# Four graph layers in one launch: layer 0 with one sum per block and rows made 1024 columns at a time, layer 1's adjacency loaded ahead of its values, layer 2's last keys among its scores

## The chip, the cores and the metric

One core of a Trainium2 chip runs one program. The metric is the device time of one execution in microseconds; for the kernel before it is 2761.85 us, the median of three runs (2760.64 to 2762.16). Lower is better.

## The reference, cut to what matters

`x` is 3327 x 256, `adj` 3327 x 3327 and sparse. Four graph networks follow each other, each fed by `h = relu(layernorm(x))` and added to `x`:

```python
def _L0(cur, incidence_m):
    mask = incidence_m > 0
    head = mask.astype(incidence_m.dtype)
    head = head / maximum(sqrt(sum(head * head, axis=-1, keepdims=True)), 1e-12)
    inc = incidence_m + head
    return (inc @ cur) / sum(inc, axis=-1, keepdims=True)
# _L1: adj @ x for two gates; attention exp(-leaky(s_left + s_right)) where adj != 0; x_a = attn @ h; x_b = adj @ (x @ W)
# _L2: softmax(q @ k.T / 16 + adj + adj) @ v, with q, k, v = x @ Wq.T + bq, ...
# _L3: two layers of softmax(Wh @ Ws.T) * adj @ Wh
h = relu(layernorm(x)); x = x + _L0(h, adj)
h = relu(layernorm(x)); x = x + _L1(h, adj, adj, ...)
h = relu(layernorm(x)); x = x + _L2(h, adj, adj, ...)
h = relu(layernorm(x)); x = x + _L3(h, adj, W_stack)
```

## The kernel before, in words

Rows are padded to 26 blocks of 128. The program calls its stages layers 0, 1, 2, 3 and 4 (3 and 4 are the two of `_L3`). Each engine has its own instruction list, written out by hand, and semaphores join the lists; every engine works through its list in order. Wherever a product has to be more exact than one pass in `fp32r` gives, an operand is held as a high part and a low part (high: a copy to `fp32r` by ScalarE; low: the value less that copy, by VectorE or GpSimd), and the product is high x high + low x high + high x low.

**Layer 0** goes block by block (`layer0(half, k)` in every engine's list), a block being 128 rows of `adj`, in 7 chunks of 512 columns (the last has 256). For a block, GpSimd makes the masks of chunks 0 to 3 (`mask`, L2178), ScalarE those of 4 to 6 and all counts (`count`, L1245 and L1254), VectorE adds the counts (`degree_count`, L1717), GpSimd takes the root, VectorE the inverse (`inverse_norm`, L1724, L1725) and the rows `mask * s + adj` with their sum (`incidence`, L1730), chunk by chunk; that is done four chunks ahead of the product. TensorE transposes a chunk two chunks ahead (`turn_row`, L811), ScalarE makes its high part (`hi_part`, L1210), VectorE its low part (`lo_part`, L1645), and TensorE multiplies (`multiply`, L821, L824): 512 columns hold high x high and high x low beside each other, 256 more add low x high to the first half. Of the block before, ScalarE copies the second half of the sums (`side_copy`, L1219, chunk 0), VectorE adds the halves (`epilogue0_sums`, L1742, chunk 1), scales them, adds the base and takes the variance (`epilogue0`, L1750 to L1658, chunk 2), GpSimd takes its power (`norm0`, L2158), VectorE normalises (`epilogue_h`, L1663 and L1664, chunk 3), TensorE turns the features (`turn_h`, L833, chunk 5), ScalarE copies them out (`ht_copy`, chunk 6). `row`, `row_in`, the sum bank, `new_x` and `new_h` exist twice. SP issues all loads and stores in order (`slot`).

**From layer 0 to layer 1** SP waits for layer 0's last product, loads the features of pieces of blocks (`load_h_piece`, `load_ht_piece`), stores the last block, waits for its stores, loads the last piece, and then issues the first four pairs of adjacency tiles (`load_adj_1`, L742). Layer 1 goes through 9 groups (eight of 3 blocks, one of 2) x 13 pairs of blocks; each pair takes a tile of `adj` transposed, its high part (`adj_hi_part`, L1336) and low part (`adj_lo_part`, L2205), the logit and its exponential (L1328), and twelve products each for type sum and attention (`multiply_1`, L922 to L926).

**From layer 1 to layer 2** TensorE makes the keys, two units for each of 9 groups (`prep`, L1036), out of layer 1's features staged on chip; ScalarE makes the high part (L1434), VectorE the low part (L1955). Between the groups' units stand the pieces of layer 1's last group (`ONE_TAIL_PE`, `_ACT`, `_DVE`): mix after group 1, attention after 2, the features' transposes (`turn_h_1`, L977) after 7, with ScalarE's normalisation (L1369) after 5 and copy (L1376) after 7. The last group's features reach the stage by a store and a load; after its keys SP loads the first query's features (`load_ht(2, 0)` into `ht_g`) and three adjacency tiles. `attend(n)` starts with `query(n, 0)` (L1048, high L1456, low L1966), then scores of pair q (`scores`, L1066 to L1068) run 18 steps (LEAD) ahead of the products of pair p (`multiply`, L1105 to L1109). The score banks are three, taken in turn; VectorE empties them (L1988) and keeps the maximum (L2013).

Of the kernel before, what the change touches and what calls it, by code (L numbers as in the profile page):

```python
# [20 lines left out]
P = 128  # L21
D = 256
# [77 lines left out]
def each(value):  # L100
# [6 lines left out]
    "value_in": each(16), "value_hi": each(GROUPS), "value_lo": each(GROUPS), "ht_in": each(16 * GROUPS),  # L107
# [130 lines left out]
def graph_layers(nc, x, adj, adj_t, adj_t_end, eye, low_pad, w_sa, a_sa, w_gcnb, b_gcnb, gate_w, gate_b, w_q, w_k, w_v, b_q, b_k,  # L238
                 b_v, w_stack, w_stack_t, out):
    with ExitStack() as ctx:  # L240
# [76 lines left out]
        one_sb("above_rows", [P, 2 * D])  # L317
        logit = one_sb("logit", [P, 2, 2, MAXW])
        att = one_sb("att", [P, 2, 2, MAXW])
        type_t = one_sb("type_t", [P, DC, MAXW])  # L320
        att_t = one_sb("att_t", [P, DC, MAXW])
        att_sum = one_sb("att_sum", [P, MAXW])
        mixed = one_sb("mixed", [P, 3, D])
        x_1 = one_sb("x_1", [P, 3, D])
        h_1 = one_sb("h_1", [P, 3, D])
        hto_1 = one_sb("hto_1", [P, 3, DC, P])
# [48 lines left out]
        def st(k, a, w=1):  # L375
# [10 lines left out]
            "side_done", "sums_read")}  # L386
# [5 lines left out]
        features = ["h_done", "h_turned", "h_out"]  # L392
# [38 lines left out]
        def prep_bank(unit):  # L431
            return ps[:, 5 + unit % 3, :]
# [28 lines left out]
        def staged(g):  # L461

            if g < GROUPS - 2:
                return stage_2[:, g]
            part = left_row[:, (g - GROUPS + 2) * 2 * MAXW:(g - GROUPS + 3) * 2 * MAXW]
            return part.rearrange("p (b c n) -> p b c n", c=DC, n=P)
# [28 lines left out]

        UNIT0 = [DC * g for g in range(GROUPS)]
# [19 lines left out]
        def _(sp):  # L516
# [30 lines left out]

            def layer_loads(n, base_from, stores, freed_by, per, freed_after):
# [25 lines left out]
                def slot(half, k):  # L574
# [18 lines left out]
                if n == 0:  # L593

                    sp.wait_ge(s["multiplied"], steps * NB)
                    load_h_piece(0)
                    load_h_piece(1)
                if n == 0:

                    sp.wait_ge(s["turned"], steps * NB)  # L600
                    stored_until(PIECES[3])
                    load_ht_piece(2)
                if n == 0:
                    load_h_piece(2)
# [84 lines left out]
            def attend(n):  # L689
                s = layers[n]  # L690
                if n == 2:
                    sp.wait_ge(*s.at("prep_mm", UNITS))
                    load_ht(n, 0)
                for t in range(ADJ_RING):
                    load_adj_t(n, t)
                for p in range(-LEAD, PAIRS):
# [17 lines left out]
                    if p >= 0 and step == STEPS - 2:  # L714
                        wait_past(sp, *s.at("stored", 16 * STORES[n] * g))
                        load_base(n, g)
# [23 lines left out]
            def load_adj_1(t):  # L740
# [1663 lines left out]
```

## Time and profile before

| | |
|---|---|
| profiled execution | 2760.79 us, span 2758.9 us, 43119 instructions |
| PE, PEld | 2587.9 us (94%), 2454.3 us (89%) |
| DVE, ACT, POOL | 1982.2 (72%), 1531.7 (56%), 2001.0 (73%) |
| mean granted TensorE clock | 0.991 |
| layer 0's products | 47.0 to 415.3 us |
| layer 1's products | 442.6 to 1002.4 us |
| layer 2's first scores | 1050.25 us |

PE is TensorE's matmul, PEld its weight load (overlapped), DVE VectorE, ACT ScalarE, POOL GpSimd, SP the queue that issues DMAs. L12 is line 12 of the kernel. A timeline row has start and duration in us, engine, line, operation, output<-inputs, partitions x elements, count, and in brackets the idle time ahead of it on its engine with what ended it. Matmul durations overlap: the distance of starts is the pace.

### The profile page before, as it was taken

What the parts mean: (1) busy time and instruction counts of PE and PEld (TensorE: products, weight loads), DVE (VectorE), ACT (ScalarE), POOL (GpSimd) and SP (SyncE); (2) the same over time, 40 slices, a digit from 0 to 9 for tenths busy, and PEclk for the clock granted to TensorE, in tenths of its full rate; (3) what the DMA queues carried; (4) which work ended last, traced back from release to release, by engine and by line L of the source; (5) the groups of instructions that cost most, each with busy time, mean ns of one, the idle gap of its engine ahead of it and who ended that gap; (6) DMA issues with size and microseconds to landing.
All of it is one profiled execution on the core that took longest, in us unless ns stands there. A gap on an engine that the chain in (4) does not pass through costs nothing. (4 is left out here: it accounts for less than half of the span.)

```text
span 2758.9 us, 43119 instructions
## 1 busy us (share of the span) xinstructions
PE 2587.9 (94%) x14928; PEld 2454.3 (89%) x14928; DVE 1982.2 (72%) x3721; ACT 1531.7 (56%) x2760; POOL 2001.0 (73%) x1315
## 2 busy tenths in 40 slices
PE   3889997999999987999999999999999899999997
PEld 3777777999999976999999989999999889999997
DVE  7888885777777766677777656666667666666666
ACT  4666764566666642344444465555556555555554
POOL 4555545778887843887788877777778777787887
PEclk9999998999999999999999999999999999999999
DMA  5444544333333335333333432333334533333333
GB/s 177 142 156 163 163 136 156 94 104 104 104 108 120 104 109 189 94 109 110 115 109 104 142 117 86 114 104 104 104 102 129 170 106 109 105 115 111 100 108 108
DMA packets 198618, 331.09 MB, mean 120 GB/s; under 512 B 14464, under 2 KB 138240, under 8 KB 195072
## 3 DMA queue, kind: packets, MB, share of 16 engines
q1 hardware_dynamic: 194496, 324.40, 37.4%
q10 hardware_dynamic: 3904, 3.93, 0.5%
q8 instruction: 119, 1.95, 0.3%
q14 instruction: 99, 0.81, 0.1%
HBM read 286.86 MB, written 41.42 MB: 119 GB/s over the span
## 5 line engine op out<-in xcount | busy, mean ns | idle before, releaser
L2253 POOL TENSOR_TENSOR wts_lo<-ring,wts_hi 128x768 fp32r<-128x768 f32 (+1 forms) x351 | 631.5, 1800 | 289.8 <-ACT wts_hi L1512 288.7
L2261 POOL TENSOR_TENSOR ring<-ring,top_m 128x768 f32<-128x768 f32 (+1 forms) x321 | 586.2, 1826 | 43.4 <-ACT top_m L1499 43.4
L1105 PE MATMUL ps<-wts_hi,values 128*128 128x384 f32 (+1 forms) x1404 | 487.5, 347 | 29.8 <-POOL wts_lo L2253 26.8
L1512 ACT ACTIVATE wts_hi<-ring 128x768 fp32r<-128x768 f32 (+1 forms) x351 | 288.0, 821 | 384.9 <-PE ps L1109 373.6
L1066 PE MATMUL ps<-q_hi,keys 128*128 128x384 f32 (+1 forms) x1404 | 478.6, 341 | 12.1 <-DVE ring L1988 5.7
L1107 PE MATMUL ps<-wts_lo,values 128*128 128x384 f32 (+1 forms) x1404 | 467.8, 333 | 0.0
L1109 PE MATMUL ps<-wts_hi,values 128*128 128x384 f32 (+1 forms) x1404 | 467.7, 333 | 0.0
L1067 PE MATMUL ps<-q_lo,keys 128*128 128x384 f32 (+1 forms) x1404 | 467.1, 333 | 0.0
L1068 PE MATMUL ps<-q_hi,keys 128*128 128x384 f32 (+1 forms) x1404 | 466.9, 333 | 0.0
L2013 DVE TENSOR_TENSOR ps<-ps,ring 128x384 f32<-128x384 f32 (+1 forms) x648 | 355.1, 548 | 57.8 <-ACT ring L1474 23.6
L2040 DVE TENSOR_TENSOR ring<-ps,adj_ring 128x768 f32<-128x768 f32 (+1 forms) x234 | 216.3, 924 | 152.7 <-ACT ps L1487 152.0
L1474 ACT ACTIVATE ring<-ps 128x384 f32<-128x384 f32 (+1 forms) x450 | 214.4, 478 | 190.1 <-PE ps L1068 189.9
L1105 PEld LDWEIGHTS ps<-wts_hi,values 128*128 128x128 f32 x1404 | 264.8, 189 | 44.2 <-POOL wts_lo L2253 25.5
L1066 PEld LDWEIGHTS ps<-q_hi,keys 128*128 128x128 f32 x1404 | 264.5, 188 | 18.7 <-DVE ring L1988 8.3
L1107 PEld LDWEIGHTS ps<-wts_lo,values 128*128 128x128 f32 x1404 | 265.0, 189 | 5.3
L2205 POOL TENSOR_TENSOR adj_lo<-adj,adj_hi 128x768 fp32r<-128x768 f32 (+1 forms) x117 | 208.5, 1782 | 79.5 <-ACT adj_hi L1336 78.4
L1067 PEld LDWEIGHTS ps<-q_lo,keys 128*128 128x128 f32 x1404 | 264.6, 188 | 0.3
L1109 PEld LDWEIGHTS ps<-wts_hi,values 128*128 128x128 f32 x1404 | 264.7, 189 | 0.0
L1068 PEld LDWEIGHTS ps<-q_hi,keys 128*128 128x128 f32 x1404 | 264.1, 188 | 0.0
L2212 POOL TENSOR_TENSOR att_lo<-att,att_hi 128x768 fp32r<-128x768 f32 (+1 forms) x117 | 217.5, 1859 | 41.9 <-DVE att L1836 41.8
L1487 ACT ACTIVATE ps<-ring 128x768 f32<-128x768 f32 (+1 forms) x234 | 184.3, 788 | 33.2 <-DVE acc L2061 19.8
L821 PE MATMUL ps<-values,turned_hi 128*128 128x512 f32 x520 | 198.7, 416 | 0.1
(190 smaller groups left out, 5755.5 us busy)
## 6 DMA issues: line engine op xcount, KB each, us to landing
adj_ring<-in_adj_t SPq DMA_DIRECT2D x312, 384.0 KB, 3.1
adj<-in_adj_t SPq DMA_DIRECT2D x104, 384.0 KB, 3.1
row_in<-in_adj SPq DMA_DIRECT2D x26, 1024.0 KB, 5.2
row_in<-in_adj SPq DMA_DIRECT2D x26, 640.0 KB, 4.0
adj_ring<-in_adj_t_end SPq DMA_DIRECT2D x39, 256.0 KB, 3.1
ht_g<-ht_mid SPq DMA_DIRECT2D x24, 384.0 KB, 4.5
ht_mid<-hto_g SPq DMA_DIRECT2D x16, 384.0 KB, 4.7
keys<-ht_mid SPq DMA_DIRECT2D x32, 192.0 KB, 3.9
```

The source lines that it names most:

```text
L1066: pe.matmul(bank, keys[:, i, 0, of_j], q_hi[:, i, 0:GW[g]], start=(i == 0), stop=False)
L1067: pe.matmul(bank, keys[:, i, 0, of_j], q_lo[:, i, 0:GW[g]], start=False, stop=False)
L1068: mm = pe.matmul(bank, keys[:, i, 1, of_j], q_hi[:, i, 0:GW[g]], start=False, stop=(i == DC - 1))
L1105: pe.matmul(bank, values[:, jb, 0, of_d], hi[:, u, 0:wide], start=(jb == 0), stop=False, skip_group_check=True)
L1107: pe.matmul(bank, values[:, jb, 0, of_d], lo[:, u, 0:wide], start=False, stop=False, skip_group_check=True)
L1109: mm = pe.matmul(bank, values[:, jb, 1, of_d], hi[:, u, 0:wide], start=False, stop=(jb == NB - 1), skip_group_check=True)
L1512: act.activation(wts_hi[:, t % 2, :, 0:GW[t // STEPS]], slot_of(t), ACT.Copy).then_inc(s["hi_done"], 1)
L2013: dve.tensor_tensor(so_far, so_far, scores, ALU.max).then_inc(s["top"], 1)
L2040: dve.tensor_tensor(slot_of(t), e_ps[:, :, 0:GW[t // STEPS]], adj_ring[:, t % ADJ_RING, :, 0:GW[t // STEPS]], ALU.mult)\
L2212: nc.gpsimd.tensor_tensor(att_lo[:, t % 2, :, 0:wide], att[:, t % 2, :, 0:wide], att_hi[:, t % 2, :, 0:wide].bitcast(F32), ALU.subtract)\
L2253: nc.gpsimd.tensor_tensor(wts_lo[:, t % 2, :, 0:wide], slot_of(t), wts_hi[:, t % 2, :, 0:wide].bitcast(F32), ALU.subtract)\
L2261: nc.gpsimd.tensor_tensor(slot_of(t), slot_of(t), top_m[:, None, 0:GW[g]].broadcast_to((P, 2, GW[g])), ALU.subtract).then_inc(s["subbed"], 1)
```

## The change

- Layer 0's product: three multiplies of 256 columns for each 128 columns of `adj`, all into one sum of 256 columns, instead of one of 512 and one of 256. `side_copy`, the addition of the halves and the semaphore `side_done` go.
- `incidence` works at even chunks only, on two chunks (1024 columns; the last alone has 256), and then counts both as ready.
- The normalisation of layer 0 is one ScalarE instruction (`normalised_0`, at chunk 4) with a shift that VectorE makes in one column (`shift_0`, at chunk 3).
- Two pairs of layer 1's adjacency are loaded once layer 0's rows are ready, the third ahead of the third piece of features, the fourth where all four stood. The transposed features of the third piece are loaded in the last block's slot.
- Layer 2: adjacency tiles 0 to 2 are issued ahead of layer 1's last store; the first query reads group 0's staged features; the keys of the last group are made at pair 4 of the scores, from a stage of their own (`stage_end`); the transposes and copies of layer 1's last group stand after group 6's keys.

```diff
...
-                    pe.matmul(bank, turned_hi[j][:, i * P:(i + 1) * P],
-                              vals[:, jb, :, :].rearrange("p s d -> p (s d)"),
-                              start=(jb == 0), stop=False, skip_group_check=True)
+                    for part in range(2):
+                        pe.matmul(bank[:, 0:D], turned_hi[j][:, i * P:(i + 1) * P], vals[:, jb, part, :],
+                                  start=(jb == 0 and part == 0), stop=False, skip_group_check=True)
                     mm = pe.matmul(bank[:, 0:D], turned_lo[j][:, i * P:(i + 1) * P], vals[:, jb, 0, :],
                                    start=False, stop=(jb == NB - 1), skip_group_check=True)
...
-            def side_copy(s, half, k):
+            def normalised_0(s, half, k):
                 b = 2 * half + k
-                act.wait_ge(s["multiplied"], NCH * (b + 1))
-                wait_past(act, s["sums_read"], b - 1 + s["block0"])
-                act.activation(side[k][:], sum_ps[k][:, D:2 * D], ACT.Copy).then_inc(s["side_done"], 1)
+                act.wait_ge(s["shift"], b + 1)
+                wait_past(act, s["stored"][k], 16 * 3 * half)
+                act.activation(new_h[k][:], new_x[k][:], ACT.Relu, bias=st(k, 19), scale=st(k, 13))\
+                   .then_inc(s["h_done"], 1)
...
-                        if c == 0:
-                            side_copy(s, *previous(half, k))
+                        if c == 4:
+                            normalised_0(s, *previous(half, k))
                         if c == 6:
                             ht_copy(s, *previous(half, k))
...
-                w = width(c)
+                if c % 2:
+                    return
+                w = width(c) + (width(c + 1) if c + 1 < NCH else 0)
                 dve.scalar_tensor_tensor(out=row[k][:, cols(c, w)], in0=row[k][:, cols(c, w)], scalar=st(k, 16),
                                          in1=row_in[k][:, cols(c, w)], op0=ALU.mult, op1=ALU.add,
-                                         accum_out=part[k][:, 1, c:c + 1]).then_inc(s["ready"], 1)
+                                         accum_out=part[k][:, 1, c // 2:c // 2 + 1])\
+                   .then_inc(s["ready"], min(2, NCH - c))
...
+                dve.scalar_tensor_tensor(out=new_x[k][:], in0=sum_ps[k][:, 0:D], scalar=st(k, 18), in1=base[k][:],
+                                         op0=ALU.mult, op1=ALU.add).then_inc(s["sums_read"], 1)
...
+            def shift_0(s, half, k):
+                dve.wait_ge(s["rstd"], 2 * half + k + 1)
+                dve.tensor_scalar(st(k, 19), st(k, 10), st(k, 13), -1.0, ALU.mult, ALU.mult).then_inc(s["shift"], 1)
...
-                        sp.wait_ge(s["turned"], steps * (NB - 1))
                         stored_until(PIECES[2])
                         load_ht_piece(0)
                         load_ht_piece(1)
+                        stored_until(PIECES[3])
+                        load_ht_piece(2)
...
+                sp.wait_ge(s["ready"], steps * NB)
+                load_adj_1(0)
+                load_adj_1(1)
+                sp.wait_ge(s["multiplied"], steps * NB)
+                load_h_piece(0)
+                load_h_piece(1)
+                load_adj_1(2)
+                load_h_piece(2)
                 store(NB // 2 - 1, 1)
                 stored_until(NB)
...
             load_mix(2)
+            for t in range(ADJ_RING):
+                load_adj_t(2, t)
             store_1(GROUPS - 1)
...
-            ONE_TAIL_PE = {1: mix, 2: turn_att, 7: turn_h_1}
+            ONE_TAIL_PE = {1: mix, 2: turn_att, 6: turn_h_1}
...
+                features = ht_g
+                if n == 2 and g == 0:
+                    features = staged(0)
...
+                    if n == 2 and q == PREP_END_AT:
+                        prep(n, last)
+                    if n == 2 and q == STEPS - 1:
+                        pe.wait_ge(*s.at("prep_lo", UNITS))
...
-                    for g in range(GROUPS):
+                    for g in range(last):
                         prep(n, g)
                         if g in ONE_TAIL_PE:
                             for k in range(GB[last]):
                                 ONE_TAIL_PE[g](last, k)
-                    pe.wait_ge(*s.at("prep_lo", UNITS))
+                    pe.wait_ge(*s.at("prep_lo", UNIT0[last]))
+                    pe.wait_ge(first["h_out"], NB)
```

`PREP_END_AT` is 4; ScalarE's and VectorE's lists get `prep(n, GROUPS - 1)` at the same q.

## Rows read from the trace of the kernel before

**Rows 1.** The page, PE's busy tenths in 40 slices of 69 us.

```profile
PE   3889997999999987999999999999999899999997
```

**Rows 2.** Stretches: start:end, length, busy of PE, PEld, DVE, ACT, POOL; clock; DMA; GB/s.

```profile
215.00:285.00 70.00, 63.23 (x396) 53.91 (x397) 62.50 (x165) 49.89 (x130) 39.77 (x49) 1.00 0.47 157
428.00:432.00 4.00, 0.00 (x0) 0.00 (x0) 0.00 (x0) 1.14 (x2) 0.00 (x0) 0.50 1.10 347
```

**Rows 3.** The waits, 75 to 410 us: us in total, times, longest.

```profile
PE ps L811 <- DVE rows L1730: 31.2, 66, 1.1
```

**Rows 4.** Timeline, one block of layer 0.

```profile
269.79 0.16 DVE L1717 TENSOR_REDUCE stat<-part 128x1 f32<-128x7 f32 x1 [0.36 <-ACT rows L1245]
...
271.51 0.75 DVE L1730 SCALAR_TENSOR_TENSOR rows<-rows,stat,row_in 128x512 f32<-128x512 f32 x1
...
272.42 0.63 PE L811 MATMUL ps<-ident,rows 128*128 128x128 f32 x4 [0.67 <-DVE rows L1730]
...
273.23 0.69 DVE L1664 TENSOR_SCALAR new_h<-new_h 128x256 f32<-128x256 f32 x1
...
273.38 0.39 PE L821 MATMUL ps<-values,turned_hi 128*128 128x512 f32 x1
...
273.73 0.40 PE L821 MATMUL ps<-values,turned_hi 128*128 128x512 f32 x1
...
275.62 1.08 DVE L1730 SCALAR_TENSOR_TENSOR rows<-rows,stat,row_in 128x512 f32<-128x512 f32 x1
...
276.85 0.63 PE L811 MATMUL ps<-ident,rows 128*128 128x128 f32 x4 [0.29 <-DVE rows L1730]
...
277.51 0.60 ACT L1210 ACTIVATE queries<-ps 128x512 fp32r<-128x512 f32 x1
...
279.30 0.36 ACT L1219 ACTIVATE side<-ps 128x256 f32<-128x256 f32 x1
...
281.94 0.57 ACT L1210 ACTIVATE turned_hi<-ps 128x512 fp32r<-128x512 f32 x1
...
283.16 0.48 DVE L1730 SCALAR_TENSOR_TENSOR rows<-rows,stat,row_in 128x256 f32<-128x256 f32 x1
...
284.01 0.16 DVE L1717 TENSOR_REDUCE stat<-part 128x1 f32<-128x7 f32 x1 [0.37 <-ACT rows L1245]
```

**Rows 5.** Timeline, PE and PEld in layer 1's last group.

```profile
982.07 0.28 PE L922 MATMUL ps<-att_hi,values 128*128 128x256 f32 x1
...
983.38 0.28 PE L926 MATMUL ps<-att_hi,values 128*128 128x256 f32 x1
...
983.27 0.19 PEld L926 LDWEIGHTS ps<-att_hi,values 128*128 128x128 f32 x1
```

**Rows 6.** Timeline, from layer 0 to layer 1.

```profile
427.58 0.80 ACT L1328 ACTIVATE ps<-logit 128x768 f32<-128x768 f32 x1
...
434.60 8.29 SPq L742 DMA_DIRECT2D adj<-in_adj_t  x5
439.75 0.84 ACT L1336 ACTIVATE adj_hi<-adj 128x768 fp32r<-128x768 f32 x1 [10.62 <-DMA adj<-in_adj_t]
...
442.59 0.66 PE L922 MATMUL ps<-adj_hi,values 128*128 128x384 f32 x1 [18.08 <-POOL adj_lo L2205]
```

**Rows 7.** Timelines of ACT, DVE and PE, from layer 1 to layer 2.

```profile
1025.73 1.10 ACT L1369 ACTIVATE h<-x,stat 128x256 f32<-128x256 f32 x2 [1.70 <-DVE stat L1898]
...
1049.58 0.62 DVE L1966 SCALAR_TENSOR_TENSOR q_lo<-ps,bias_col,q_hi 128x384 fp32r<-128x384 f32 x1 [0.95 <-ACT q_hi L1456]
...
1026.49 3.06 PE L1036 MATMUL ps<-left_row,weights 128*128 128x384 f32 x8
...
1037.17 3.78 PE L1036 MATMUL ps<-left_row,weights 128*128 128x256 f32 x8 [7.18 <-DMA left_row<-ht_mid]
1044.46 4.47 PE L1048 MATMUL ps<-ht_g,weights 128*128 128x384 f32 x8 [3.51 <-DMA ht_g<-ht_mid]
1050.25 0.45 PE L1066 MATMUL ps<-q_hi,keys 128*128 128x384 f32 x1 [1.32 <-DVE q_lo L1966]
```

More of the change, by code:

```diff
@@ L391, in graph_layers @@
         normed = ["var", "rstd"]
-        features = ["h_done", "h_turned", "h_out"]
+        features = ["shift", "h_done", "h_turned", "h_out"]
         own_pairs = [["stored"]]
@@ L431, in prep_bank @@
         def prep_bank(unit):
-            return ps[:, 5 + unit % 3, :]
+            return ps[:, 5 + unit % 3 if unit < UNITS - 1 else 5, :]
         def slot_of(p):
@@ L546, in load_h_piece, with load_adj_1 @@
                   .then_inc(first["h_piece"][i], 16)
+            def load_adj_1(t):
+                source = adj_t[t] if t < (GROUPS - 1) * STEPS else adj_t_end[t - (GROUPS - 1) * STEPS]
+                sp.dma_start(adj_1[:, t % ADJ_RING_1, :, 0:GW[t // STEPS]], source)\
+                  .then_inc(first["adj_in"][t % ADJ_RING_1], 16)
             def layer_loads(n, base_from, stores, freed_by, per, freed_after):
@@ L690, in attend @@
                 s = layers[n]
[L691 to L695, printed above, removed]
+                if n > 2:
+                    for t in range(ADJ_RING):
+                        load_adj_t(n, t)
                 for p in range(-LEAD, PAIRS):
@@ L753, in store_1 @@
                 sp.dma_start(several(x_mid[1], g), x_1[:, 0:GB[g]]).then_inc(first["stored"], 16)
-            for t in range(ADJ_RING_1):
-                load_adj_1(t)
+            load_adj_1(3)
             for p in range(PAIRS):
@@ L790, in _ @@
             load_mix(2)
+            for t in range(ADJ_RING):
+                load_adj_t(2, t)
             store_1(GROUPS - 1)
@@ L1033, in prep @@
                     bank = prep_bank(unit)
-                    wait_past(pe, *s.at("prep_lo", unit - 2))
+                    wait_past(pe, *s.at("prep_lo", unit - 2 if unit < UNITS - 1 else unit - 1))
                     for i in range(DC):
@@ L1042, in query @@
                 s = layers[n]
-                pe.wait_ge(*s.at("ht_in", 16 * (g + 1)))
+                features = ht_g
+                if n == 2 and g == 0:
+                    features = staged(0)
+                else:
+                    pe.wait_ge(*s.at("ht_in", 16 * (g if n == 2 else g + 1)))
                 for o in range(DC):
@@ L1049, in query @@
                                        weights[:, i, QUERY_AT + o * P:QUERY_AT + (o + 1) * P],
-                                       ht_g[:, 0:GB[g], i, :], start=(i == 0), stop=(i == DC - 1))
+                                       features[:, 0:GB[g], i, :], start=(i == 0), stop=(i == DC - 1))
                     mm.then_inc(s["query_mm"], 1)
@@ L1287, in _ @@
             blocks(act, layer0)
-            side_copy(s, *end)
             def value_hi_1(g):
@@ L1305, in _ @@
             left_copy(1)
+            normalised_0(phases[0], *end)
             value_hi_1(0)
@@ L1566, in attend @@
                     q = p + LEAD
+                    if n == 2 and q == PREP_END_AT:
+                        prep(n, GROUPS - 1)
                     if n > 2 and q in KEYS_AT:
@@ L1610, in _ @@
                 if n == 2:
-                    for g in range(GROUPS):
+                    for g in range(GROUPS - 1):
                         prep(n, g)
@@ L2106, in attend @@
                     q = p + LEAD
+                    if n == 2 and q == PREP_END_AT:
+                        prep(n, GROUPS - 1)
                     if n == 3 and q == 1:
@@ L2138, in _ @@
                 if n == 2:
-                    for g in range(GROUPS):
+                    for g in range(GROUPS - 1):
                         prep(n, g)
```

63 lines of the change are left out of this document (21 added, 42 removed).

## The prediction

> **What bounds the kernel now.** I read the page's slices first: TensorE (PE) is busy 9 tenths almost everywhere, so a gain must come from a place where it isn't, and the seventh slice, 414 to 483 us, is one [rows 1]. The table by stretch, second, tells the kinds of place apart. In layer 0 PE is busy 63.23 of 70 us at full clock, and VectorE (DVE) 62.50. Between layers 0 and 1 PE does nothing, at granted clock 0.50 (the 1.2 GHz level) [rows 2]. The waits, third, name layer 0's stall: PE's transposes wait 31.2 us in all for VectorE's rows [rows 3]. But VectorE waits too: its degree count stands 0.36 us for ScalarE (ACT) in every block [rows 4], which speaks for a loop of several engines, not for one full engine.
>
> The timeline of one block gives the loop. The degree count (L1717) comes at 269.79 and, one block later, at 284.01: a period of 14.22 us. Between them: the first rows (L1730) start at 271.51; transposes of chunk 0 start at 272.42; VectorE then does a low part, the two passes of the normalisation, a low part, chunk 1, a low part, and at 275.62 chunk 2; transposes of chunk 2 start at 276.85; ScalarE's high part of it at 277.51; then ScalarE is in order, with copies and counts, through the high part of chunk 4 at 281.94, until the last count releases L1717 at 284.01. So the period is 2.63 (count to transpose 0) + 4.43 (to transpose 2) + 0.66 (to its high part) + 6.50 (ScalarE's list) = 14.22. Whatever isn't on these four pieces costs nothing.
>
> **Layer 0, PE.** The pair of one 512-column and one 256-column multiply repeats after 0.35 us (273.38 to 273.73) [rows 4]. After the change it is three of 256 columns. Layer 1's last group runs just such a stream, a weight load before each: from 982.07 to 983.38 are 11 steps, 0.119 us each [rows 5], so three cost 0.357. That is 0.01 more, x26 = 0.26 us a block; PE without waits needs about 12.2 us a block (14.22 less some 2.0 of waits and restarts), so 12.4 hides under 14. Cost on the path: 0.0 to 0.3; I take 0.
>
> The Trainium skill (TensorE: Matmul & The Clock Gate, "Back-to-back issue gap" and "LDWEIGHTS") says that the spacing of such a stream is set by load and multiply together, a load of 128 columns being about 107 ns. The 0.119 of [rows 5] agrees with a load that is hidden.
>
> **Layer 0, the rows in pairs.** A pass over 512 columns has 0.75, one over 256 has 0.48 [rows 4]; 0.08 of each lies under the next instruction. So 1024 columns hold VectorE 0.67 + 2 x 0.27 = 1.21 alone. Beside GpSimd's masks the 512 pass takes 1.08 instead of 0.75, so a pair then takes 1.21 to 1.87. Chunk 0 now comes with chunk 1, on the first piece: +0.54 alone, up to +0.75 if GpSimd's next mask begins before the pair ends. I take +0.6.
>
> **Second piece, transpose 0 to transpose 2.** From the end of the first pass (272.42 less 0.23 of hand-over) to transpose 2 (276.85) are now 4.66 us. After: a low part 0.61, the shift 0.15 (as L1898), ScalarE's normalisation 0.5 (half of two at 1.10 in [rows 7]), which stands in its order ahead of the high part of chunk 0 and so delays it; that high part 0.6, the low part of chunk 0 0.6 (both as long as the 512-wide ones beside them), the pair (2,3) under the masks 1.55 to 1.87, say 1.7, and 0.23: 0.61 + 0.15 + 0.05 + 0.5 + 0.6 + 0.05 + 0.6 + 1.7 + 0.23 = 4.5, so -0.2. This is where the 0.69 us of L1664 and the pass before it (L1663), taken off VectorE, go: chunk 3 now has to be made before chunk 2 may be used, and VectorE waits for ScalarE. **ScalarE's list** loses side_copy at 279.30, 0.36 with 0.1 of overlap; at most 0.26 comes back, as the next high part may find its transposes not there: -0.2. VectorE's sum of halves (L1742) was off the loop: 0.
>
> Per block +0.6 - 0.2 - 0.2 = +0.2, with ends at 0.54 - 0.4 - 0.4 = -0.25 and 0.75 - 0.0 - 0.15 = +0.6. Over 25 periods: **+5 us, -6 to +15**. Loads of rows are released by the same counts (4 and 7) and stay ahead of their masks.
>
> **Between layers 0 and 1.** PE's first product at 442.59 waits for adj_lo, that for adj_hi at 439.75, that 10.62 us for the adjacency pair, whose load was issued at 434.60, behind the last block's stores and the features. exp(0) had run at 427.58 [rows 6]. After the change pairs 0 and 1 are issued when the last rows are ready (about 411), ahead of the value loads; they have landed long before. Next late is ScalarE's own list: the exp, then one value copy, up to 429.1 (the idle time of 10.62 ahead of 439.75 starts there). So adj_hi(0) starts at 429.1 and what follows moves with it, in the same order: **-10.6**. The normalisation of block 25 adds up to 0.5 there (ht_copy waits for PE afterwards anyway): 0 to +0.5. On SP, pair 2 stands before 12 blocks of features; these (1.5 MB) are wanted by value_hi(4), five products later; pair 3 is behind the stores and wanted at about 439 (the third product after 429.1, some 3.4 us each), while the same stores used to be done at 434.6 with 1.5 MB more ahead of them. A late pair 3 would cost its lateness, 0 to 4. The transposed features of blocks 12 to 23 move ahead of block 24's stores: a wait of some 5 us for block 23's in an SP queue that has nothing else due. The low clock at the restart stays.
>
> **Between layers 1 and 2.** PE waits 7.18 us for the last group's features before its key units at 1037.17, 3.51 more for ht_g, then runs the query at half clock, 4.47 us; first scores at 1050.25 [rows 7]. After: group 8's keys move behind, the query reads the staged tile, so both DMA waits leave. The units before last start at 1026.49 and take 2.6 us, and the four small transposes now before them 0.5: PE is free at 1029.6; its last unit's high and low part, 0.58 + 0.62 and two hand-overs, end at 1031.0, which is next late (h_out is there by 1028.4, as the transposes moved up). The query at full clock 2.7, high 0.58, low 0.62, hand-overs 0.1: first scores at 1035.0, **-15.2** (bounds -14 to -15.5).
> Then the two last key units stand inside the scores. Eight products of 256 columns took 3.78 at half clock [rows 7], so 1.7 to 1.9 at full; ScalarE's 0.47 is idle time there, but VectorE waits for the first unit and adds two passes of 0.5 (0.62 is one of 384 columns). PE and VectorE take turns in this stage, through three banks, so it is on the path: +1.7, 0.9 to 2.3. The features' load (stores at 1028.5 + 3.7, load 2.7: 1035) is in before the fifth pair of scores, 1043. Adjacency loads ahead of store_1 on SP: three issues of 0.5 us each at about 1016, when SP is idle: 0. The values are loaded at the same steps as before. Sum: **-13.5, -11.7 to -14.6**.
>
> **Sum.** The profiled execution took 2760.79 us (span 2758.9 and 1.9 around it), 1.06 below the median of the three runs. 2760.8 + 5 - 10.6 - 13.5 = 2741.7, and + 1.1 for the median: **2743**. Layers 2 to 4 after the first scores keep their order and only shift. With all bounds: 2731 to 2759.
>
> **Rivals.**
> - *VectorE's load set layer 0's pace.* It is busy 89% there [rows 2], and loses L1663, L1664, L1742, three fixed parts, gains the shift: some 1.9 us. PE would then reach 12.9 or so a block: -1.3 x 25 = -33, total 2705. For it: PE's waits name VectorE [rows 3]. Against: VectorE itself waits in each block [rows 4], and the pair lengthens what PE waits for. Chance 0.14, with smaller gains between.
> - *The early loads give less.* Pair 3 or the features come late, or the low clock lasts longer: half of -10.6 is lost, 2748; both transitions half: 2755. Against: the stores were in by 434.6 with more traffic ahead. Chance 0.12.
> - *The third weight load isn't hidden* (the slower side). Place: each 128 columns of layer 0's products. A load lasts 0.19 us [rows 5]; paced by it, three multiplies take 0.57, +0.22 x 26 = 5.7 us, a block 17.9 instead of 14.4: total 2743 + 25 x 3.5 = 2830. It decides once a block is 1.2 us longer than today's ((24.1 + 5.5) / 25), so when PE's need grows by 3.2 us, from 12.2 to 15.4. Against: 0.119 a step in [rows 5]. Chance 0.05.
> - *Layer 0's row loop is worse than my bound* (a pair holds up a mask, and the count behind it): +0.9 a block, 2760, no change. Against: the masks are done some 5 us before their counts are due. Chance 0.04.
> By the Trainium skill's 107 ns (the same page, "LDWEIGHTS"), added whole to each 128 columns as an estimate, PE would need 15.0 us a block and the total be some 2757.
>
> **How the numbers follow.** The forecast (both stalls gone, layer 0 between -0.25 and +0.6 a block) has 0.65, its own range 2732 to 2755. A measurement of this kernel tells 0.2%, 5.5 us, from no change. Faster: 0.65 + 0.14 + 0.10 = 0.89; same 0.05; slower 0.06. Range 2722 to 2757: it takes in the first rival's smaller gains, and leaves out its greater part, the third rival and the last.
>
> **What would show it.** In the profile after: the first product of layer 1 some 10.6 us sooner after layer 0's last one (27 us now), ScalarE's wait on the adjacency gone; first scores 32.5 us after layer 1's last product instead of 47.9, with key units at full clock behind four score pairs; layer 0's period 14.0 to 14.8, VectorE's busy share down to about 0.75, and a 1024 pass of 1.7 to 1.9 under the masks. A period of 13.3 or less breaks my loop; a third load shows as a pitch over 0.13 in the 256-column stream.

## The result

The changed kernel takes 2738.43 us (median of 4 runs, 2738.14 to 2740.72); the kernel before, run beside it, 2762.01 us (2760.64 to 2763.07). The ratio is 0.9915, 95% interval 0.9899 to 0.993. Forecast: 2743 us, range 2722 to 2757, faster with 0.89. The range held the time, and the sum was 4.6 us too high.

The page after: the span and PE's busy tenths in 40 slices. In the seventh slice PE was idle enough for a 7 [rows 1]; it is an 8 now.

```profile
span 2736.7 us, 44264 instructions
...
PE   3999998999999998999999999999999899999997
```

The same stretch of layer 0 as in [rows 2]: PE (TensorE) is busy 64.38 us where it was 63.23, and VectorE (DVE) only 51.37 where it was 62.50. Eleven of 70 us came off VectorE, and PE gained one.

```profile
215.00:285.00 70.00, 64.38 (x530) 61.99 (x530) 51.37 (x131) 51.28 (x130) 44.87 (x51) 1.00 0.49 162
```

The waits after, 75 to 410 us. PE still waits for the rows, 27.2 us where it had 31.2 [rows 3], in fewer and longer waits; and VectorE now waits 53.1 us for ScalarE's high parts.

```profile
DVE turned_lo L1658 <- ACT turned_hi L1220: 53.1, 47, 1.5
PE ps L812 <- DVE rows L1738: 27.2, 47, 1.2
```

The timeline of one block after (start, duration, engine and line, idle time before and who ended it). It is to be held beside [rows 4].

```profile
268.17 0.16 DVE L1723 TENSOR_REDUCE stat<-part 128x1 f32<-128x7 f32 x1 [0.31 <-ACT rows L1256]
...
269.99 1.28 DVE L1738 SCALAR_TENSOR_TENSOR rows<-rows,stat,row_in 128x1024 f32<-128x1024 f32 x1
270.22 1.11 POOL L2186 TENSOR_TENSOR spare<-minus_half 128x1 f32<-128x1 f32 x1
...
271.29 1.49 POOL L2187 TENSOR_SCALAR rows<-row_in 128x512 f32<-128x512 f32 x1
271.43 0.63 PE L812 MATMUL ps<-ident,rows 128*128 128x128 f32 x4 [0.99 <-DVE rows L1738]
...
273.16 0.69 DVE L1658 TENSOR_TENSOR turned_lo<-ps,turned_hi 128x512 fp32r<-128x512 f32 x1 [0.82 <-ACT turned_hi L1220]
...
273.77 1.28 DVE L1738 SCALAR_TENSOR_TENSOR rows<-rows,stat,row_in 128x1024 f32<-128x1024 f32 x1
...
275.20 0.63 PE L812 MATMUL ps<-ident,rows 128*128 128x128 f32 x4 [0.19 <-DVE rows L1738]
...
275.86 0.60 ACT L1220 ACTIVATE queries<-ps 128x512 fp32r<-128x512 f32 x1
...
282.20 0.16 DVE L1723 TENSOR_REDUCE stat<-part 128x1 f32<-128x7 f32 x1 [0.31 <-ACT rows L1256]
```

The period, from one degree count to the next, is 282.20 - 268.17 = 14.03 us, in the forecast's four pieces 3.26 + 3.77 + 0.66 + 6.34; before it was 2.63 + 4.43 + 0.66 + 6.50 = 14.22.

From layer 0 to layer 1, against [rows 6]. Layer 0's last product starts at 413.0 (415.3 before). The adjacency's first two transfers are issued at 414.31, behind block 24's stores; ScalarE makes the first high part at 427.78 without a wait, and the first product starts at 430.59.

```profile
414.31 0.96 SPq L553 DMA_DIRECT2D adj<-in_adj_t  x2
...
420.46 0.84 ACT L1305 ACTIVATE values<-values 128x768 fp32r<-128x768 f32 x1 [0.95 <-DMA values<-h_mid]
...
427.78 0.83 ACT L1347 ACTIVATE adj_hi<-adj 128x768 fp32r<-128x768 f32 x1
...
430.59 0.66 PE L923 MATMUL ps<-adj_hi,values 128*128 128x384 f32 x1 [8.76 <-POOL adj_lo L2214]
```

From layer 1 to layer 2, PE's timeline against [rows 7]: no DMA wait is left, the query takes 2.85 us instead of 4.47, and the last keys come at 1032.39, among the scores.

```profile
1019.63 2.85 PE L1053 MATMUL ps<-stage,weights 128*128 128x384 f32 x8 [1.32 <-DVE keys L1962]
1023.80 0.45 PE L1071 MATMUL ps<-q_hi,keys 128*128 128x384 f32 x1 [1.32 <-DVE q_lo L1973]
...
1032.39 1.89 PE L1037 MATMUL ps<-stage_end,weights 128*128 128x256 f32 x8
```

Cut at PE's landmarks (first starts and last starts of its products), one profiled execution of each kernel, in us:

| kernel | layer 0's last product | to layer 1's first | layer 1 | to layer 2's first scores | from there to the last product |
|---|---|---|---|---|---|
| before | 415.3 | 27.3 | 559.8 | 47.9 | 1700.4 |
| after | 413.0 | 17.6 | 560.1 | 33.1 | 1704.7 |

So the span's -22.2 is -2.3 - 9.7 + 0.3 - 14.8 + 4.3, to rounding. The experiments below are cut at the same five landmarks.

### The profile page after: what moved, and what is told of

Read it like the earlier page. It is cut to its first block and busy times, and to the rows that moved or that the text cites. A ratio compares the mean times of both kernels' runs of the same rounds, so it can differ in the third digit from the quotient of the medians.

```text
span 2736.7 us, 44264 instructions
## 1 busy us (share of the span) xinstructions
PE 2588.9 (95%) x15604; PEld 2494.6 (91%) x15604; DVE 1922.4 (70%) x3513; ACT 1537.5 (56%) x2760; POOL 2023.3 (74%) x1315
## 5 line engine op out<-in xcount | busy, mean ns | idle before, releaser
L823 PE MATMUL ps<-values,turned_hi 128*128 128x256 f32 x1040 | 203.4, 294 | 0.0
```

## The experiments

In the runs on layer 0, theory 1 is the forecast's own: the layer is a loop of four pieces (count, first rows, rows of chunk 2, ScalarE's list). In those on the transitions, theory 1 is that the edit undone accounts for a wait that went. All kernels are edits of the changed kernel (2738.4 us) and are timed against the kernel before. A period given below without further words is that of most blocks of the layer (14.22 before, 14.03 after).

### Single rows, two ways

```diff
-                if c % 2:
-                    return
-                w = width(c) + (width(c + 1) if c + 1 < NCH else 0)
+                w = width(c)
...
```

> The changed kernel with one part undone: rows are made chunk by chunk (7 passes of 512 columns a block) instead of in pairs; everything else stays. Theory 1 (a loop of several engines sets layer 0's pace; of the pairs only their length ahead of chunk 0's and chunk 2's transposes counts): the count-to-first-transpose piece goes from 3.26 us back to 2.7, the piece to chunk 2's transposes from 3.77 to 3.6 (then TensorE's own need), a block from 14.03 to 13.3 us, the whole to 2720 us (2715 to 2726), faster than both kernels. Theory 2 (VectorE's load sets the pace, so the pairs are a gain of their fixed parts): VectorE has 0.4 us more work a block, the whole goes up by some 10 us, to 2748.

Measured: **2715.74 us** (2715.41 to 2718.48), ratio 0.9834 [0.982, 0.9849]. Theory 1. The same stretch of layer 0 and one block:

```profile
215.00:285.00 70.00, 66.67 (x561) 65.00 (x560) 56.70 (x169) 52.64 (x138) 40.74 (x51) 1.00 0.52 172
```

```profile
255.99 0.16 DVE L1723 TENSOR_REDUCE stat<-part 128x1 f32<-128x7 f32 x1 [0.31 <-ACT rows L1256]
...
258.66 0.63 PE L812 MATMUL ps<-ident,rows 128*128 128x128 f32 x4 [0.51 <-DVE rows L1736]
...
262.07 0.60 PE L812 MATMUL ps<-ident,rows 128*128 128x128 f32 x4
...
262.93 0.60 ACT L1220 ACTIVATE queries<-ps 128x512 fp32r<-128x512 f32 x1
...
269.15 0.16 DVE L1723 TENSOR_REDUCE stat<-part 128x1 f32<-128x7 f32 x1 [0.31 <-ACT rows L1256]
```

VectorE is busier than in the changed kernel (56.70 against 51.37), and PE gets more done (66.67). The block's pieces are 2.67 + 3.41 + 0.86 + 6.22 = 13.16: the first piece has its 0.59 back, and the second loses 0.36 more. Chunk 2 no longer waits for chunk 3, and its transposes (262.07) start without any wait, so TensorE's own list sets this piece now.

Not every block keeps that pace: over the 8 blocks from 242.8 us the mean is 13.35, because two of them took 14.50 and 13.37. Five blocks of the layer are late like this, and in each of them GpSimd's masks had waited 0.9 to 1.7 us for the load of the adjacency rows. The changed kernel, with its longer period, has such waits of 0.6 us at most.

The second way leaves only chunks 0 and 1 single:

```diff
-                if c % 2:
-                    return
-                w = width(c) + (width(c + 1) if c + 1 < NCH else 0)
+                if c in (3, 5):
+                    return
+                w = width(c) + (width(c + 1) if c in (2, 4) else 0)
...
```

> The changed kernel with chunks 0 and 1 made singly and chunks 2 to 5 still in pairs. Theory 1 (loop): the first piece back to 2.7 us, the second stays at 3.77 because the pair (2,3) stays: a block 13.5 us, the whole 2725 us, 5 us behind the kernel with all rows single. Theory 2 (VectorE's load): 0.13 us more a block, +3 us, 2741.

Measured: 2723.27 us (2721.0 to 2724.72), ratio 0.9861 [0.9845, 0.9878]. Theory 1. The period is 13.42. Two thirds of the gain come with chunks 0 and 1 alone (15.2 of 22.7 us).

### The normalisation on VectorE again

```diff
-                dve.tensor_scalar(st(k, 19), st(k, 10), st(k, 13), -1.0, ALU.mult, ALU.mult).then_inc(s["shift"], 1)
+                link(dve.tensor_scalar(new_h[k][:], new_x[k][:], st(k, 10), st(k, 13), ALU.subtract, ALU.mult))
+                dve.tensor_scalar(new_h[k][:], new_h[k][:], 0.0, None, ALU.max).then_inc(s["h_done"], 1)
```

(ScalarE's `normalised_0` goes.)

> The changed kernel with one part undone: VectorE normalises layer 0's features in two passes of 256 columns again, ScalarE's instruction and the shift go; pairs and single sum stay. Theory 1 (loop): VectorE's two passes (1.05 us) stand where it otherwise waits for ScalarE's high part of chunk 0, which in turn no longer waits for the normalisation; chunk 2's transposes come 3.8 us after chunk 0's instead of 3.77: no change, 2738 to 2740 us. Theory 2 (VectorE's load): 0.9 us more a block, +22 us, 2760.

Measured: 2737.43 us (2735.96 to 2741.26), ratio 0.9913 [0.9898, 0.9928]. Theory 1: with rows in pairs, moving the normalisation is worth nothing. The waits say why: VectorE had waited 53.1 us for ScalarE after the change, and here it does the two passes in that time.

```profile
DVE turned_lo L1655 <- ACT turned_hi L1220: 35.9, 26, 1.5
```

Beside single rows the normalisation was not run by itself. The kernel before and the one with single rows differ within layer 0's blocks only by it and by the one sum, and their periods are 14.22 and 13.15. Two sums cost 0.14 us a block in the run below and 0.23 in the last one of this section; so some 0.8 to 0.9 us a block falls to the normalisation there, by difference.

### Two sums again

The multiplies of 512 and 256 columns, ScalarE's copy of the second sum and VectorE's addition are back; the rows stay in pairs.

```diff
-                    for part in range(2):
-                        pe.matmul(bank[:, 0:D], turned_hi[j][:, i * P:(i + 1) * P], vals[:, jb, part, :],
-                                  start=(jb == 0 and part == 0), stop=False, skip_group_check=True)
+                    pe.matmul(bank, turned_hi[j][:, i * P:(i + 1) * P],
+                              vals[:, jb, :, :].rearrange("p s d -> p (s d)"),
+                              start=(jb == 0), stop=False, skip_group_check=True)
```

> The changed kernel with one part undone: the product writes 512 and 256 columns into two halves, ScalarE copies the second half out, VectorE adds them; pairs and ScalarE's normalisation stay. Theory 1 (loop): VectorE's addition falls in idle time, ScalarE's copy lengthens its list by 0.16 to 0.26 us a block: +4 to +6 us, 2743. Theory 2 (VectorE's load): the addition 0.34 us and its wait: +9 us and more, 2747. If the third weight load cost anything on the path, this run would be faster than the changed kernel instead.

Measured: 2738.19 us (2737.67 to 2741.31), ratio 0.9916 [0.9901, 0.9931]. By the times a miss: no change. The trace shows theory 1's cost where it was expected, in a smaller size: the period is 14.17 (14.03 after), layer 0's last product comes at 416.2 instead of 413.0, so +3.2, in the profiled execution. That execution then took 1701.3 us from layer 2's first scores on, the changed kernel's 1704.7: 3.4 us in stages where the two kernels are the same. What differs there is the granted clock, as the next section shows.

### The adjacency behind, and then the features too

First, the adjacency's transfers alone are issued behind the stores again:

```diff
-                sp.wait_ge(s["ready"], steps * NB)
-                load_adj_1(0)
-                load_adj_1(1)
...
-                load_adj_1(2)
...
-            load_adj_1(3)
+            for t in range(ADJ_RING_1):
+                load_adj_1(t)
```

> The changed kernel, with layer 1's first adjacency transfers issued behind its feature pieces and stores again, as before the change. Theory 1: the shorter way from layer 0's last product to layer 1's first (17.6 us after, 27.3 before) comes from these transfers alone, since ScalarE makes the first adjacency half without a wait as soon as its value copies are done. Then all of the 9.7 us returns: 2738.4 + 9.7 = 2748 (2744 to 2752), with the half waiting for the adjacency's transfer again. Theory 2: the value copies and the logits set the first product anyway, and the shortening came with the other edits: 2738 to 2741.

Measured: 2742.97 us (2741.42 to 2744.04), ratio 0.9931 [0.9916, 0.9946]: +4.5. Neither theory: the transition is 23.2 us, so 5.6 of the 9.7 are back. SyncE's queue and ScalarE there:

```profile
428.89 7.36 SPq L553 DMA_DIRECT2D adj<-in_adj_t  x5
...
433.13 0.84 ACT L1344 ACTIVATE adj_hi<-adj 128x768 fp32r<-128x768 f32 x1 [6.90 <-DMA adj<-in_adj_t]
```

The last block's stores start at 422.04, and the adjacency is issued at 428.89, 16.2 us after layer 0's last product (412.7); before the change it was 19.3 (434.60, [rows 6]). The other edit to this queue was the third piece of transposed features. So it was put back too:

```diff
-                        stored_until(PIECES[3])
-                        load_ht_piece(2)
...
+                stored_until(PIECES[3])
+                load_ht_piece(2)
                 load_h_piece(2)
```

> The changed kernel with the adjacency transfers behind (as in the run before that did this alone) and the third piece of transposed features loaded behind the first two feature pieces again. Theory 1: the 4.1 us that did not return with the adjacency alone belong to this piece: it holds up SyncE's queue, so the last block's stores, and with them the adjacency behind them, leave about 4 us later. Then layer 1's first product comes 27.3 us after layer 0's last (23.2 with the adjacency alone, 17.6 as changed), total 2738.4 + 9.7 = 2748 (2744 to 2751). Theory 2: the 4.1 us belong to ScalarE's and VectorE's shorter epilogue (block 25's copies); the piece changes nothing: 23.2 us, 2743.

Measured: 2746.76 us (2743.56 to 2749.2), ratio 0.9942 [0.9926, 0.9959]. Theory 1: the transition is 28.7 us, 5.4 more (27.3 before the change). The last block's stores start 9.3 us after the last product in both runs; but the first of them now takes 3.25 us to issue instead of 0.33, and the adjacency is issued at 433.78, 20.4 after the last product. Its own load is then 1.2 us slower too (5.4 us from issue to the first high part, for 4.2).

```profile
416.49 3.74 SPq L548 DMA_DIRECT2D values<-h_mid  x1
422.71 3.25 SPq L575 DMA_DIRECT2D x_mid<-new_x  x1
...
433.78 1.89 SPq L553 DMA_DIRECT2D adj<-in_adj_t  x4
```

The two shares, 5.6 and 5.4, hold for this order of undoing. The piece alone behind, with the adjacency still ahead of it, was not run; there the adjacency doesn't stand behind the piece, so it may cost nothing.

### The last keys ahead of the scores, and then the tail late too

```diff
-                    if n == 2 and q == PREP_END_AT:
-                        prep(n, last)
...
-                    for g in range(last):
+                    for g in range(GROUPS):
                         prep(n, g)
...
```

(ScalarE's and VectorE's lists change alike.)

> The changed kernel, with layer 2's last group of keys made ahead of the first scores again. Theory 1: the whole shortening of this transition, 14.8 us up to the first scores less the 0.75 us that the keys cost among the scores, comes from this place: 2738.4 + 14.0 = 2752 (2749 to 2755), and the key products wait for the last group's features at a lower granted clock again. Theory 2: only the keys' own products count, 8 of 1.89 us at full clock at the most overlapped with the query products, and the wait for the last features falls into other waits: 2741 to 2745.

Measured: 2746.76 us (2743.11 to 2749.33), ratio 0.9944 [0.9929, 0.9959]: +8.3, between the theories. The transition is 41.4 us, 8.3 of 14.8. PE's timeline:

```profile
1023.89 3.62 PE L1037 MATMUL ps<-stage_end,weights 128*128 128x256 f32 x8 [4.91 <-DMA stage_end<-ht_mid]
1028.60 2.85 PE L1053 MATMUL ps<-stage,weights 128*128 128x384 f32 x8 [1.08 <-DVE keys L1956]
```

The wait for the features is 4.91 instead of 7.18 us [rows 7], and the query still reads staged features: no 3.51 us of wait, and 2.85 us instead of 4.47. The first difference should be the stores of the last group, whose transposes stand behind group 6's keys. Undone too:

```diff
-            ONE_TAIL_PE = {1: mix, 2: turn_att, 6: turn_h_1}
+            ONE_TAIL_PE = {1: mix, 2: turn_att, 7: turn_h_1}
...
```

(ScalarE's copies of the transposes move from 6 to 7 too.)

> The changed kernel with the last keys ahead of the scores (as in the run before that did this alone) and layer 1's last transposes and copies behind group 7's keys again. Theory 1: of the 6.5 us that did not return with the keys alone, 2.3 belong to the stores of the last group, which leave so much sooner, and the other 4.2 to the query that reads staged features. Then PE's wait for the last group's features is 7.2 us again (4.91 with the keys alone) and the first scores come 43.7 us after layer 1's last product (41.4 with the keys alone): 2749 (2746 to 2752). Theory 2: all 6.5 us belong to the query: no change, 41.4 us, 2747.

Measured: 2746.71 us (2744.51 to 2749.19), ratio 0.9946 [0.9931, 0.9961]. The time doesn't tell it from the run before, the profile does: the wait is 7.12 us (7.2 expected) and the transition 43.8 us (43.7 expected). Theory 1.

```profile
1025.96 3.78 PE L1037 MATMUL ps<-stage_end,weights 128*128 128x256 f32 x8 [7.12 <-DMA stage_end<-ht_mid]
```

So the 14.8 us are, undone in this order: the last keys among the scores 8.3, the earlier tail 2.4, and the remaining 4.1 the staged query with whatever else is left (by difference; it was not undone by itself).

### Further than both kernels

Single rows, and the adjacency's first transfers ahead of block 24's stores:

```diff
                         load_ht_piece(2)
+                        sp.wait_ge(s["ready"], steps * NB)
+                        load_adj_1(0)
+                        load_adj_1(1)
```

> Incidence rows made 512 columns at a time (2715.7 us so far) and layer 1's first two adjacency transfers issued ahead of block 24's stores, so that they and the feature pieces behind them no longer wait in SyncE's queue for ScalarE's copy of block 24. Theory 1: ScalarE's first two value copies waited 1.20 and 2.10 us for their pieces, because the adjacency's bytes were still moving; they go: 2713.0 (2711 to 2715). Theory 2: the pieces are released by the last product, not by the queue, and the adjacency's bytes only move past the other transfers: no change, 2715 to 2718.

Measured: 2714.44 us (2713.42 to 2717.33), ratio 0.983 [0.9815, 0.9845]. Not told apart from single rows alone (0.9834). The value copies still wait 1.05 and 1.47 us for their pieces (1.20 and 2.10), and the transition is 17.8 us instead of 18.6: theory 1's waits got shorter and did not go. The pieces are issued only after the last product, whatever goes ahead of them.

Single rows, and GpSimd makes the mask of chunk 4 too:

```diff
-MASKS_POOL = 4
+MASKS_POOL = 5
-COUNTS_AT = [(4,), (5, 2), (6, 3), (), (), (), ()]
+COUNTS_AT = [(5,), (6, 2), (3, 4), (), (), (), ()]
```

> Incidence rows made 512 columns at a time (2715.7 us so far) and besides the mask of chunk 4 made by GpSimd, so that ScalarE runs one pass (Copy with its sum) over it in place of two (Relu and Sign), 0.68 us less in its list of a block. Theory 1: ScalarE's list is still the longest part of the loop (period 13.35 us), and falls until TensorE's own work of a block (66.67 us busy in 70 us, so 12.7 us) sets it: 12.8 us, 25 x 0.55 = 14 us less: 2702 (2699 to 2708). Theory 2: GpSimd's fifth mask falls among VectorE's passes, each holds the next by about 0.4 us on the path, and the gain is lost: 2714 to 2722.

Measured: **2704.01 us** (2703.53 to 2704.52), ratio 0.9791 [0.9774, 0.9807]. Theory 1: the mean period is 12.83 us ((363.1 - 42.4) / 25; 13.38 with single rows), and PE is full in this stretch.

```profile
215.00:285.00 70.00, 69.92 (x595) 68.86 (x594) 60.61 (x175) 53.77 (x145) 53.37 (x67) 1.00 0.49 168
```

The mean hides two kinds of block. Most take 12.48 us, but six of the last nineteen take 12.6 to 14.2, and in each of the six GpSimd's masks had waited for the load of the rows (the longest wait is in the block of 14.24 us):

```profile
187.58 0.19 POOL L2184 TENSOR_TENSOR spare<-minus_half 128x1 f32<-128x1 f32 x1 [2.43 <-DMA row_in<-in_adj]
```

Over the nineteen this is 5.4 us. On top of it, two sums per block again (the edit above), since TensorE is now the bound in most blocks:

> The fastest kernel so far (single chunks and five masks on GpSimd, 2704.0 us, where TensorE is busy 69.25 of 70 us in layer 0) with the two sums per block again: multiplies of 512 and 256 columns, ScalarE's copy of the second sum and VectorE's addition. Theory 1: TensorE now sets the loop's pace, and what the single sum adds there (a third weight load for each 128 columns, 0.26 us a block) is on the path: 26 x 0.26 = 6.8 us faster, less what ScalarE's copy takes: 2698 to 2701. Theory 2: ScalarE's list is as near to the limit as TensorE, and the copy (0.3 us a block) costs more than the multiplies give: 2704 to 2712.

Measured: 2702.55 us (2699.97 to 2704.57), ratio 0.9786 [0.9771, 0.98]. Inconclusive by the times: the intervals overlap, and the mean period is 12.81 against 12.83. The trace has two opposite effects in it. All of the last nineteen blocks take 12.71 us (to 0.02), so two sums cost 0.23 us in a steady block, as theory 2 said, and PE's busy time falls to 68.80; but no mask waits for a load any more, and the late blocks are gone. Why the loads come in time here is not shown. This is the fastest kernel of the study, with the one before it, 2.1% under the kernel before the change.

## Why the prediction was right, step by step

**The loop of layer 0: right in kind, one term mis-sized.** First piece: +0.6 was said, +0.63 came (0.53 by the wider pass, 0.10 because it starts later after the count). ScalarE's list: -0.2 said, -0.16 came; two sums put +0.14 back into the period. Second piece: -0.2 said, -0.66 came. The term is the pair of chunks 2 and 3 under GpSimd's masks, for which 1.7 us was taken. It lasts 1.28, and 1.20 of it is on the path (273.77 to 274.97, where the next instruction starts); the 0.50 is the whole miss of the piece. The sign that the forecast named, a 1024-column pass of 1.7 to 1.9 us under the masks, did not come. All 70 pairs between 75 and 410 us agree, and the 512-column passes before the change had 875 ns with the masks' share:

```profile
L1738 DVE SCALAR_TENSOR_TENSOR rows<-rows,stat,row_in 128x1024 f32<-128x1024 f32 x70 | 89.5, 1279 | 2.4
```

Per block that makes -0.19 instead of +0.2. The layer ended 2.3 us sooner instead of 5 later: 7.3 us of error, inside the bounds of -6 to +15. It is not the 4.8 us of 25 x 0.19, in part because the first two periods grew, from 12.50 and 12.63 to 13.24 and 13.12 us.

The forecast asked what the whole change does to the loop, and that hid what its parts do: the pairs alone cost 0.88 us a block (14.03 for 13.15), nearly all that the other edits gave.

**From layer 0 to layer 1: -10.6 said, -9.7 came.** The wait that goes was named rightly, and what is late next too (ScalarE's list up to the high part). Two things were wrong in the working. The adjacency was to be issued at about 411 and was issued at 414.31, behind block 24's stores; its transfers then share their time with the value pieces, and ScalarE waits 0.95 and 1.29 us for these (with the adjacency behind it waits for neither). And the step was put down to the adjacency alone, the move of the third piece of transposed features only weighed as harmless. With none undone the transition is 17.6, with the adjacency 23.2, with both 28.7: once the adjacency is behind, the piece is worth another 5.4. Whether it adds anything beside an early adjacency stays open. Pair 3, issued at 431.86, cost nothing that the trace shows.

**From layer 1 to layer 2: -15.2 said, -14.8 came** (first scores 32.6 us after the last product forecast, 33.1 measured).

**The last keys among the scores: +1.7 said, nothing that can be told from zero came.** From the first scores to the first products it was 54.1 us before and 54.8 after; in the two runs with the keys ahead of the scores 54.1 and 54.5; and with the keys among them 53.8 to 54.8 in nine profiles of ten (the tenth, 56.6, has a stretch at the low clock inside). So the key units found idle time of PE, and the step that put them on the path, by PE and VectorE taking turns, was wrong. PE's busy time in this stage, before and after:

```profile
1050.25:1104.35 54.10, 45.93 (x242) 41.98 (x242) 41.47 (x80) 12.38 (x17) 23.13 (x14) 1.00 0.63 209
```

```profile
1023.80:1078.57 54.77, 47.58 (x250) 43.50 (x250) 42.45 (x82) 13.33 (x19) 23.13 (x14) 0.99 0.65 210
```

**The stages behind: nothing said, +4.3 came, and it goes with the granted clock.** From layer 2's first scores on the changed kernel's profile took 1704.7 us and that of the kernel before 1700.4. In every profile the granted clock falls from 1.00 to 0.50 (2.4 to 1.2 GHz) for some short stretches there. Most begin within, or up to 1.5 us behind, one of PE's waits of 1.9 to 3.4 us, as those for the first products of layers 2, 3 and 4. The sum of the stretches differs from one execution to another:

| time at the low clock behind the first scores, us | first scores to last product, us |
|---|---|
| 13.7 | before 1700.4; keys first 1700.2; keys first, tail late 1700.5; single rows 1700.5; five masks, two sums 1700.4 |
| 17.1 | two sums 1701.3; chunks 0 and 1 single 1701.3; adjacency first 1701.4; five masks 1701.5 |
| 20.5 | changed kernel 1704.7; adjacency behind 1704.0; adjacency and piece behind 1704.1 |
| 23.9 | normalisation on VectorE 1707.3 |

The same 7 us of the program (from 53.2 us after the first scores) in the changed kernel and in the one with single rows, 17 multiplies at a clock of 0.53 against 33 at 1.00:

```profile
1077.00:1084.00 7.00, 5.43 (x17) 5.46 (x18) 4.23 (x8) 1.89 (x4) 7.00 (x5) 0.53 0.32 105
```

```profile
1058.00:1065.00 7.00, 5.79 (x33) 5.82 (x34) 4.79 (x9) 2.11 (x3) 7.00 (x5) 1.00 0.31 102
```

At equal time at the low clock (the first line of the table) the kernels with the keys among the scores are at most 0.2 us behind the others, which also bounds what the keys cost.

**How the errors stood together.** For the profiled execution -19.1 us was forecast, and the span fell by 22.2: layer 0 gave 7.3 more than forecast and the keys 1.7, the first transition took 0.9 of it, the second 0.4, layer 1 0.3, and the stages behind the first scores 4.3, which the sum did not have. That the result lies only 4.6 us under the forecast is partly luck: these 4.3 us covered more than half of layer 0's error. (6.8 us more at the low clock can cost some 3.4 us, at half the pace; the rest of the 4.3 is not accounted for.)

**The rivals.** VectorE's load as the pace: refuted, 11 of 70 us left it and the period fell by 0.19; single rows gave 5 of them back, and the kernel got faster. The early loads give less: 0.9 us less, not 5. The third weight load: the three loads of a 128-column step repeat after 0.36 us in layer 0 (two steps from 275.90 to 276.62), 0.12 each, where the two multiplies before took 0.35; the 0.57 of the rival did not come:

```profile
275.90 0.31 PEld L823 LDWEIGHTS ps<-values,turned_hi 128*128 128x128 f32 x2
...
276.62 0.31 PEld L823 LDWEIGHTS ps<-values,turned_hi 128*128 128x128 f32 x2
```

The row loop worse than my bound: it was better than the middle of it.

**Not settled.** Why the low clock behind the first scores lasts 13.7 us in one execution and 20.5 or more in another. The three kernels at 20.5 and the one at 23.9 all have rows in pairs throughout, one sum and the keys among the scores, which may be chance or not; with one profile each it can't be said. The kernels' other executions scatter as much, and mostly with the clock too: with the keys ahead of the scores 2743.11, 2745.41, 2748.1 and 2749.33 us at mean clocks of 0.994, 0.993, 0.992 and 0.991, though in two of the kernels the order of times and clocks doesn't match. A term under some 3 us had to be read in the trace, between landmarks, and with the clock beside it.

## What to carry to other kernels

When a period is a chain through several engines, a wider instruction on an engine that isn't the bound makes the chain longer at the place where the first part of its output was awaited: here rows of 1024 columns took 5 of 70 us off VectorE and cost 23 us, since chunks 0 and 2 were on the path and 1 and 3 weren't. Write the period as pieces between named instructions, and price each edit by the piece that it is in. An edit can be worth nothing beside one neighbour (the normalisation, beside pairs) and some 0.8 us a block, by difference, beside another (single rows); so time a bundle's parts too. In a serial queue (SyncE's), what a transfer waits for includes everything that stands ahead of it, and shares found by undoing edits one after another hold for that order. Before two profiles' stages are compared, compare their granted clocks.

## What the runs showed of the hardware

- **A VectorE pass with two SBUF inputs and a GpSimd mask don't hold each other alike.** In the kernel before, a 512-column pass (0.75 us alone) took 1.07 to 1.08 when it started 0.08 after a mask (42 cases between 100 and 400 us), and 0.91 to 0.92 when it started 0.24 after one (21 cases): in both it is held until some 0.41 us after the mask's start, not over its 1.49. With single rows the offsets lie between these and beyond, and the durations on one line: 1.15 at 0.00, 1.08 at 0.07, 1.00 at 0.16, 0.92 at 0.23, 0.82 at 0.33, 0.74 from 0.42 on. In the changed kernel a 1024-column pass took 1.27 to 1.28 whether a mask had started 0.42 to 1.17 us earlier (42 cases) or none had.
- **The other way round the hold is whole in these three kernels.** No mask starts within a pass between 100 and 400 us (with five masks two of them do, 0.05 and 0.09 us after the pass's start); GpSimd's one-column instruction ahead of it (0.19 us otherwise) stretches to 1.11, and the mask comes 0.09 us after the pass ends at 271.20 (the timeline of one block, above). The Trainium skill (SBUF — State Buffer, "SBUF: two separate sides") says that the shared pair is locked for the whole instruction by whichever starts first. The runs agree for VectorE's passes, and not for GpSimd's masks, which let VectorE in after 0.41 of 1.49 us. By that rule in full, as an estimate from the rows, the pair of chunks 2 and 3 that starts at 273.77 would have waited for the end of the mask that runs from 272.91 to 274.40, and taken 0.63 + 1.20 = 1.83 us of the path, more than the 1.7 of the forecast.
- **A pass of twice the columns saves little alone.** 1.28 us for 1024 columns against 0.75 for 512: 1279 ns stand for 2 x 759 in the kernel with single rows, so 0.24 us a pair.
- **Issuing a DMA on SyncE's queue can itself be drawn out.** The same store issue took 0.33 us with the adjacency behind and 3.25 us with the piece of features behind too, and everything behind it in the queue left later.
